# Values beside ones in one operand, later first value matmuls, and a reordered slot in a fused attention and FFN kernel

### Which function is being tuned?

```python
# x: (16, 2048, 1024) f32; 16 query heads, 4 K/V heads of width 64; causal window of 512
def attn(x, Wq, Wkv, Wproj):
    q, k, v = heads(x @ Wq.T), *split(x @ Wkv.T)
    q, k = rope(q / (norm(q) + 1e-6)), rope(k / (norm(k) + 1e-6))
    k, v = repeat(k, 4), repeat(v, 4)
    s = where((cols <= rows) & (cols > rows - 512), q @ k.T / 8, -inf)
    return (softmax(s) @ v) @ Wproj.T
x = x + layernorm(attn(layernorm(x), Wq, Wkv, Wproj))
x = x + layernorm(relu(layernorm(x) @ w1 + b1) @ w2 + b2)
```

### What was edited?

A chunk's values and a block of ones now lie side by side in VR, 128 columns for each K/V head, so one full matmul gives values and denominators of a head; head 0 has values in rows 0 to 63 of YS, head 1 in rows 64 to 127. ScalarE takes the logarithm in two parts and VectorE scales in two parts, and values are copied in two parts. A half's first value matmul is issued two steps after its scores instead of one, with four buffers for E. The projection's positions go from 6 and 7 to 5 and 6, the third LayerNorm's transposes from position 6 to position 0 of the slot, and its statistics from the next slot to position 8. FFN positions omit 0 and 5 instead of 3 and 6, and the lag is five. VectorE's masks, scaling and projection adds move accordingly.

```diff
-F_POS = (0, 1, 2, 4, 5, 7, 8, 9)
-F_LAG = 6
+F_POS = (1, 2, 3, 4, 6, 7, 8, 9)
+F_LAG = 5
+def attends_at(m):
+    return [n for n, late in ((m - 2, True), (m - 1, False)) if 0 <= n < NSTEPS and FIRST[n] == late]
+NSTEPS = STEP0[NTILES]
+TILE_OF = [i for i in range(NTILES) for _ in range(steps_of(i))]
+FIRST = [s % len(chunks_of(i)) == 0 for i in range(NTILES) for s in range(steps_of(i))]
+ENDED_AT = {half_end(k) - 1 + (3 if FIRST[half_end(k) - 1] else 2): k for k in range(2 * NTILES)}
-        VR = sb("VR", [128, 6 * 256], BF16, first)
-        E = [sb(f"E{p}", [128, 1024], BF16, first) for p in range(3)]
+        VR = sb("VR", [128, 6 * 512], BF16, first)
+        E = [sb(f"E{p}", [128, 1024], BF16, first) for p in range(4)]
...
-                if 2 <= i <= NTILES + 1:
-                    ln3_out(i - 2)
...
                 if 1 <= i <= NTILES:
                     x1_add(i - 1)
+                    ln3_out(i - 1)
...
                 for h in range(2):
-                    g = 2 * half + h
-                    e.matmul(YS[h * 64:(h + 1) * 64, 0:512],
-                             VR[:, (j % 6) * 256 + g * 64:(j % 6) * 256 + g * 64 + 64],
-                             E[n % 3][:, h * 512:(h + 1) * 512],
-                             start=(c == 0), stop=(c == len(ch) - 1), tile_position=(0, h * 64))
-                for h in range(2):
-                    ins = e.matmul(YS[h * 64:(h + 1) * 64, 512:1024], ones[:, :],
-                                   E[n % 3][:, h * 512:(h + 1) * 512],
-                                   start=(c == 0), stop=(c == len(ch) - 1), tile_position=(0, h * 64))
+                    o = (j % 6) * 512 + (2 * half + h) * 128
+                    ins = e.matmul(YS[:, h * 512:(h + 1) * 512], VR[:, o:o + 128],
+                                   E[n % 4][:, h * 512:(h + 1) * 512],
+                                   start=(c == 0), stop=(c == len(ch) - 1))
...
# TensorE, piece(i, p)
+                if p == 0 and 2 <= i <= NTILES + 1:
+                    t3_out(i - 2, max(8 * (i - F_LAG), 0))
...
-                if p in (6, 7) and 1 <= i <= NTILES:
-                    proj(i - 1, p - 6)
-                if p == 6 and 2 <= i <= NTILES + 1:
-                    t3_out(i - 2, max(8 * (i - F_LAG) + 5, 0))
+                if p in (5, 6) and 1 <= i <= NTILES:
+                    proj(i - 1, p - 5)
...
-                    if s > 0:
-                        attend(i, s - 1)
-                    elif i > 0:
-                        attend(i - 1, steps_of(i - 1) - 1)
+                    for n in attends_at(STEP0[i] + s):
+                        attend(n)
...
# ScalarE
-                e.activation(rs[k % 2][:], YS[:, 512:1024], AF.Ln)
+                e.activation(rs[k % 2][0:64, :], YS[64:128, 0:512], AF.Ln)
+                e.activation(rs[k % 2][64:128, :], YS[0:64, 512:1024], AF.Ln)
...
-                if p == 1 and 2 <= i <= NTILES + 1:
-                    rstd_of(3, i - 2)
-                if p == 8 and 1 <= i <= NTILES:
+                if p == 7 and 1 <= i <= NTILES:
                     rstd_of(2, i - 1)
...
+                if p == 8 and 1 <= i <= NTILES:
+                    rstd_of(3, i - 1)
...
+                    if STEP0[i] + s in ENDED_AT:
+                        recips(ENDED_AT[STEP0[i] + s])
...
# VectorE
-                e.tensor_copy(VR[:, o:o + 256], DK[:, 256:512])
+                slot = VR[:, (j % 6) * 512:(j % 6) * 512 + 512].rearrange("p (u w) -> p u w", u=2)
+                vals = DK[:, 256:512].rearrange("p (u w) -> p u w", u=2)
+                e.tensor_copy(slot[:, :, 0:64], vals[:, :, 0:64])
+                e.tensor_copy(slot[:, :, 192:256], vals[:, :, 64:128])
...
-                e.tensor_tensor(yT[i % 2][:, half * 512:(half + 1) * 512], YS[:, 0:512], rs[k % 2][:],
-                                OP.mult).then_inc(S["v_y"], 1)
+                for h in range(2):
+                    rows = slice(h * 64, (h + 1) * 64)
+                    ins = e.tensor_tensor(yT[i % 2][rows, half * 512:(half + 1) * 512],
+                                          YS[rows, h * 512:(h + 1) * 512], rs[k % 2][rows, :], OP.mult)
+                ins.then_inc(S["v_y"], 1)
...
                 if p == 0 and 2 <= i <= NTILES + 1:
-                    ln3_stats(i - 2)
+                    t3_out(i - 2)
...
-                if p in (6, 7) and 1 <= i <= NTILES:
-                    pj_stats(i - 1, p - 6)
-                if p == 6 and 2 <= i <= NTILES + 1:
-                    t3_out(i - 2)
-                if p == 8 and 1 <= i <= NTILES:
+                if p in (5, 6) and 1 <= i <= NTILES:
+                    pj_stats(i - 1, p - 5)
+                if p == 7 and 1 <= i <= NTILES:
                     pj_out(i - 1)
                 if p in (8, 9) and j < NTILES:
                     t2_out(j, p - 8)
+                if p == 8 and 1 <= i <= NTILES:
+                    ln3_stats(i - 1)
...
-                    if is_masked(i, s):
+                    at = positions_at(i, s)
+                    ended = ENDED_AT.get(STEP0[i] + s)
+                    if ended is not None and 5 in at:
+                        y_out(ended)
+                    if is_masked(i, s) and at[0] not in (0, 5):
                         mask(i, s)
-                    for p in positions_at(i, s):
+                    for p in at:
                         piece(i, p)
-                    if s == 0 and i > 0:
-                        y_out(2 * i - 1)
-                    if s == n // 2:
-                        y_out(2 * i)
+                        if is_masked(i, s) and p == at[0] and p in (0, 5):
+                            mask(i, s)
+                    if ended is not None and 5 not in at:
+                        y_out(ended)
```

More of the change, by code:

```diff
@@ L148, in build_nc @@
         masks = sb("masks", [128, 256], BF16, first)
-        ones = sb("ones", [128, 64], BF16, first)
         first.close()
@@ L291, in pool_program @@
                 w1_part(i)
-            for i in range(NTILES + 2):
-                if 2 <= i <= NTILES + 1:
-                    ln3_out(i - 2)
+            for i in range(NTILES + 1):
                 if i + 2 < NTILES:
@@ L376, in scores, with attend @@
                 ins.then_inc(S["p_s"], 1)
-            def attend(i, s):
+            def attend(n):
+                i = TILE_OF[n]
+                s = n - STEP0[i]
                 ch = chunks_of(i)
@@ L381, in attend @@
                 j = ch[c]
-                n = STEP0[i] + s
                 if is_masked(i, s):
@@ L454, in piece @@
                 if f is not None:
-                    ffn1(f, min(max(i - 2 + int(p > 6), 0), NTILES))
+                    ffn1(f, min(i - 1, NTILES))
             e.wait_ge(S["d_c"], 48)
@@ L472, in pe_program @@
                         piece(i, p)
-                    if s > 0:
-                        attend(i, s - 1)
-                    elif i > 0:
-                        attend(i - 1, steps_of(i - 1) - 1)
-            attend(NTILES - 1, steps_of(NTILES - 1) - 1)
+                    for n in attends_at(STEP0[i] + s):
+                        attend(n)
+            for m in (NSTEPS, NSTEPS + 1):
+                for n in attends_at(m):
+                    attend(n)
             for i in range(NTILES, NTILES + F_LAG):
@@ L525, in exps @@
                 e.wait_ge(S["p_s"], n + 1)
-                if n >= 3:
-                    e.wait_ge(S["p_av"], n - 2)
-                e.activation(E[n % 3][:, :], SS[:, :], AF.Exp, scale=0.125).then_inc(S["a_exp"], 1)
+                if n >= 4:
+                    e.wait_ge(S["p_av"], n - 3)
+                e.activation(E[n % 4][:, :], SS[:, :], AF.Exp, scale=0.125).then_inc(S["a_exp"], 1)
             def recips(k):
@@ L574, in act_program @@
                     exps(i, s)
+                    if STEP0[i] + s in ENDED_AT:
+                        recips(ENDED_AT[STEP0[i] + s])
                     for p in positions_at(i, s):
                         piece(i, p)
-                    if s == 0 and i > 0:
-                        recips(2 * i - 1)
-                    if s == n // 2:
-                        recips(2 * i)
             recips(2 * NTILES - 1)
@@ L618, in values @@
                 e.wait_ge(S["p_kv"], j + 1)
-                o = (j % 6) * 256
-                e.tensor_copy(VR[:, o:o + 256], DK[:, 256:512])
+                slot = VR[:, (j % 6) * 512:(j % 6) * 512 + 512].rearrange("p (u w) -> p u w", u=2)
+                vals = DK[:, 256:512].rearrange("p (u w) -> p u w", u=2)
+                e.tensor_copy(slot[:, :, 0:64], vals[:, :, 0:64])
+                e.tensor_copy(slot[:, :, 192:256], vals[:, :, 64:128])
             def sums(j, part):
@@ L666, in mask @@
                 e.wait_ge(S["a_exp"], n + 1)
-                e.tensor_tensor(heads(E[n % 3][:], 8), heads(E[n % 3][:], 8),
+                e.tensor_tensor(heads(E[n % 4][:], 8), heads(E[n % 4][:], 8),
```

(4 more changed lines are left out.)

### Where does the old version spend its time?

One profiled execution on the slowest core, in us unless ns is written; L12 is line 12 of the kernel. 1 busy time (PEld: TensorE's weight loads), 2 busy tenths in 40 slices (PEclk: granted clock), 3 DMA queues, 4 the chain that ended last, 5 costly groups with the idle time before them and its releaser, 6 DMA issues.

```text
span 1689.6 us, 23992 instructions; the slowest of 8 cores (1681.6 to 1689.6 us)
## 1 busy us (share of the span) xinstructions
PE 1523.9 (90%) x7888; PEld 630.3 (37%) x7888; DVE 757.3 (45%) x1426; ACT 641.1 (38%) x1081; POOL 125.5 (7%) x124
## 2 busy tenths in 40 slices
PE   2567799999999989999999999994799999999998
PEld 0222233333333333333333333342344444444443
DVE  2465655555555645555555555430013333333333
ACT  1235456565565445655555555541310000000000
POOL 2011011010110111101101010010000000000000
PEclk8678999999999999999999999997899999999999
DMA  9952122121221222212212112249454244424421
GB/s 186 165 100 75 38 72 92 63 75 63 81 95 63 75 81 94 76 64 75 101 63 76 63 67 96 65 112 184 151 197 159 106 174 175 172 90 162 176 85 51
DMA packets 35638, 175.73 MB, mean 104 GB/s; under 512 B 3984, under 2 KB 4000, under 8 KB 33088
## 3 DMA queue, kind: packets, MB, share of 16 engines
q1 hardware_dynamic: 32400, 117.98, 19.8%
q0 software_dynamic: 3120, 56.22, 14.2%
HBM read 129.61 MB, written 67.11 MB: 116 GB/s over the span
## 4 chain that ended last, share of the span: by engine, by line
PE 70%; DVE 11%; issue 5%; DMA 4%; ACT 4%; ACTq 4%; DVEq 2%; POOL 0%; SPq 0%; POOLq 0%
PE FB L433 16%; PE YS L493 13%; PE SS L493 13%; PE DQ L349 6%; PE YS L391 4%; PE DK L339 4%; PE SS L372 3%; PE DQ L410 3%; DMA hs<-sb_hst 3%; ACTq L503 3%; PE YS L396 2%; PE DQ L433 2%; DVE sb_qn L637 2%; ACT sb_E L528 2%; DMA sb_wq<-wq 2%
## 5 line engine op out<-in xcount | busy, mean ns | idle before, releaser
L433 PE MATMUL FB<-sb_ln3T,sb_w 128*128 128x512 bf16 x1856 | 441.5, 381 | 15.6 <-ACT sb_hst L544 12.7
L528 ACT ACTIVATE sb_E<-SS 128x1024 bf16<-128x1024 f32 x280 | 285.5, 1020 | 116.4 <-PE SS L372 116.1
L544 ACT ACTIVATE sb_hst<-FB,sb_b1f 128x512 bf16<-128x512 f32 x232 | 159.4, 687 | 311.3 <-PE FB L433 277.1
L433 PEld LDWEIGHTS FB<-sb_ln3T,sb_w 128*128 128x128 bf16 x1856 | 173.9, 98 | 222.4 <-issue 35.8
L502 ACT ACTIVATE sb_st<-sb_st,sb_epsc 128x1 f32<-128x1 f32 x128 | 36.9, 288 | 444.5 <-DVE sb_st L775 425.7
L349 PE MATMUL DQ<-sb_wq,sb_lnT 128*128 128x512 bf16 x512 | 124.9, 389 | 9.9 <-DMA sb_wq<-wq 9.9
L391 PE MATMUL YS<-sb_E,sb_VR 128*64 128x512 bf16 x560 | 114.9, 406 | 15.5 <-DVE sb_yT L677 15.5
L627 DVE TENSOR_REDUCE sb_st<-sb_sq 128x8 f32<-128x512 bf16 (+1 forms) x96 | 57.0, 594 | 150.3 <-ACT sb_sq L515 150.3
L667 DVE TENSOR_TENSOR sb_E<-sb_E,sb_masks 128x1024 bf16<-128x1024 bf16 x112 | 77.2, 689 | 105.3 <-ACT sb_E L528 104.0
L372 PE MATMUL SS<-sb_qT,sb_KT 64*128 64x512 bf16 x560 | 110.8, 392 | 8.4 <-ACT sb_E L528 8.4
L770 DVE TENSOR_TENSOR sb_w<-SS,sb_w 128x512 f32<-128x512 f32 x32 | 22.1, 691 | 210.8 <-PE SS L493 114.4
(11 more groups left out here) (77 smaller groups left out, 1530.5 us busy)
## 6 DMA issues: line engine op xcount, KB each, us to landing
hs<-sb_hst SPq DMA_DIRECT2D x64, 512.0 KB, 3.2
sb_xa<-x SPq DMA_DIRECT2D x32, 512.0 KB, 5.9
sb_xr<-x SPq DMA_DIRECT2D x32, 512.0 KB, 6.6
sb_w<-w POOLq DMA_DIRECT2D x8, 2048.0 KB, 46.6
x1s<-sb_xr SPq DMA_DIRECT2D x32, 512.0 KB, 2.7
sb_hb<-hs POOLq DMA_DIRECT2D x4, 4096.0 KB, 17.1
sb_w<-hs POOLq DMA_DIRECT2D x4, 4096.0 KB, 17.1
sb_w<-x1s SPq DMA_DIRECT2D x32, 512.0 KB, 4.4
```

The lines of the kernel that those rows point to most:

```text
L433: ins = e.matmul(f_bank(f)[:, :], w1[:, off:off + 128], ln3T[sup % 2][:, c * 512:(c + 1) * 512], start=(c == 0), stop=(c == 7))
L528: e.activation(E[n % 3][:, :], SS[:, :], AF.Exp, scale=0.125).then_inc(S["a_exp"], 1)
L544: e.activation(hst[b % 2][:, (f % 4) * 512:(f % 4) * 512 + 512], f_bank(f)[:, :], AF.Relu, bias=b1f[:, m:m + 1]).then_inc(S["a_f"], 1)
```

### What were the times without the change?

| what | value |
|---|---|
| median of the timed runs | 1694.55 us |
| the profiled execution: its time, its span | 1691.61 us, 1689.6 us |
| TensorE, VectorE, ScalarE, GpSimd busy | 1523.9, 757.3, 641.1, 125.5 us |
| TensorE busy from 600 to 1000 us, granted clock | 381.41 of 400 us, 1.00 |
| slot without FFN (transposes at 155.71 and 184.10 us) | 28.4 us |
| slot with FFN (K/V at 700.17 and 735.40 us) | 35.2 us |
| copy of the turned rows to lnT | 0.68 us |
| in slots without FFN, longest waits before K/V and before the projection, from 119 to 216 us | 1.86 and 1.14 us |
| tail: wait of the transpose at 1161.00 us for a FFN store's buffer | 19.09 us |

### What did the forecast say?

The prediction took TensorE as the bound in the attention slots, busy 95% from 600 to 1000 us. It summed 28 + 35 + 7 - 20 = 50 us gained, so 1645 us, range 1625 to 1668.

### Faster or slower?

Run time went up by 1.0%.

The kernel became slower: 1709.66 us (median of four runs, 1708.67 to 1709.99) against 1693.32 us, a ratio of 1.010 with a 95% interval of 1.008 to 1.012. The profiled execution took 1708.67 us, its span is 1706.7 us.

The account below looks back on a forecast made before the run.

Parts of the forecast that it names:

- 28 us of matmuls gone: TensorE's value and ones matmuls: 0.63 us a step becomes 0.53, so 0.10 us a step, 28 us over 280 steps.
- 35 us of waits gone: TensorE's waits for the turned queries (39.1 us) and for the scaled output (15.5 us): 35 us counted as gone.
- 7 us from the shorter lag: Lag five moves eight groups (13.9 us) from the tail into slot 5, which grows by about 6.8 us: 7 us gained.
- 20 us of newly uncovered waits: Slot head and step 5 lose the FFN group covering waits before K/V and projection: 0.6 us a tile, 20 us charged.
- the value matmul has a step more: A half's first value matmul, coming a step later, was to lose its 15.5 us wait for the scaled output.
- The two waits that the prediction feared: Uncovered waits before K/V and projection: if 1.86 and 1.14 us on every tile, 93 us over 31 tiles.
- ScalarE's second Ln and VectorE's second multiply find room: The doubled logarithm and multiply of the scaling were to fit on their engines; no cost was given.
- I count 35 of these 55 us as gone: TensorE's waits for the turned queries (39.1 us) and scaled output (15.5 us) were to shrink by 35 us.
- the two waits that were to go: TensorE's waits for VectorE's copy of the turned queries, 39.1 us, and for the scaled output before value matmuls, 15.5 us.

### Why was the prediction wrong?

The forecast was 1645 us, faster by about 3%; the kernel took 1709.66, slower by 1%. The prediction was a sum: 28 us of matmuls gone, 35 us of waits gone, 7 us from the shorter lag, 20 us of newly uncovered waits.

The main cause of the loss is the chain from a half's last value matmul over logarithm, exponential and multiply to the projection or to the next half's first value matmul. The change moved it one step later, behind the next step's exponential on ScalarE and, where that step does not hold the projection, behind the step's pieces on VectorE too; and it doubled two of its operations. In slots with ten steps and FFN groups it is hidden. In the slots with few steps, and in those before the FFN starts, it is not: TensorE waited 46.8 us for the scaled output, in 14 pieces of up to 7.1 us, where the value matmuls had waited 15.5 us before. With the reciprocals and the scaling put one step earlier in those slots alone, the value matmuls ahead of their step's pieces, and all work and positions left as changed, the kernel took 1667.83 us, 41.8 less, and these waits were 5.2 us. From the first tile's K/V to the ninth's, and over the four tiles after the sequence changes, the loss had been 24.0 + 20.7 us; 39.6 us of it came back there.

Step by step:

- The matmuls were sized rightly. Two pairs took 0.63 us a step, two full matmuls take 0.53. (The group of 1.74 us that the prediction set against the FFN group's 1.82 is the query group ahead of it in the step, not one after it; the sum isn't hurt.) The Trainium skill, "TensorEngine Tiling (Array Packing)", section "Key Properties", says that a change of the tiling mode drains TensorE. The trace agrees: an FFN group took 1.82 us ahead of the narrow pairs before the change, and takes 1.74 us ahead of the full value matmuls after it.
- The failed step is "the value matmul has a step more", by which the wait for the scaled output was to go. The sum has no term for that wait anywhere else: its 20 us for newly uncovered waits were for the copy of the turned rows before K/V and for the normalising of queries and keys before the projection. The prediction started from the stretch where TensorE is busy 95% of the time and let what it found stand for all 32 slots. In a full slot the step holds, and it is needed: with the first value matmul put back to one step, the kernel took 1839.9 us. In a slot of two steps, a step later means behind half of the slot's work, and the projection, moved one position ahead, comes first. So the wait, counted as falling from 15.5 us, rose to 46.8. (What the projection's new position alone costs was not tried.) The two waits that the prediction feared hardly moved: 15.6 us before K/V, where it had been 13.0, and 2.9 before the projection, where it had been 3.9.
- "ScalarE's second Ln and VectorE's second multiply find room" failed as well. The prediction gave no number for it; the busy shares before (38% and 45%) do leave room, but the two engines matter here by latency. With one logarithm and one multiply instead of two, the denominators left out, the changed kernel took 1693.19 us, 16.5 less. And in the old order the operand alone made the kernel slower, 1716.59 us against 1690.92: its waits for the scaled output went from 15.5 to 51.5 us and outweighed the shorter matmuls.
- "I count 35 of these 55 us as gone" failed as well. The wait for the turned queries did go, from 39.1 to 8.3 us. But another one took its place in the full slots: reciprocals now stand ahead of the FFN's eviction on ScalarE, and the FFN has one bank of PSUM in these slots, so its next group waits until ScalarE has emptied that bank. TensorE's waits from 280 to 1051 us, before the change:

```profile
PE DQ L361 <- DVE sb_qT L661: 21.3, 22, 2.6
PE YS L391 <- DVE sb_yT L677: 7.0, 18, 0.7
...
PE FB L433 <- ACT sb_hst L544: 1.6, 4, 0.6
```

After the change, the same stretch:

```profile
PE FB L440 <- ACT sb_hst L552: 26.7, 49, 1.8
PE DK L417 <- DVE sb_yT L688: 9.8, 2, 4.9
PE DK L349 <- DVE sb_lnT L619: 9.5, 22, 1.1
...
PE YS L403 <- DVE sb_yT L688: 4.0, 4, 2.3
```

  One step of ScalarE and TensorE in a full slot after the change shows how (timeline):

```profile
725.38 1.89 PE L440 MATMUL FB<-sb_ln3T,sb_w 128*128 128x512 bf16 x8 [0.23 <-ACT sb_hst L552]
...
727.61 0.63 ACT L544 ACTIVATE sb_rs<-sb_rs 128x512 f32<-128x512 f32 x1
...
728.60 0.67 ACT L552 ACTIVATE sb_hst<-FB,sb_b1f 128x512 bf16<-128x512 f32 x1
...
729.42 1.89 PE L440 MATMUL FB<-sb_ln3T,sb_w 128*128 128x512 bf16 x8 [1.39 <-ACT sb_hst L552]
```

  The FFN group ends at 727.27, its eviction starts at 728.60 behind the reciprocals, and the next group waits 1.39 us. In this stretch the two waits that were to go fell from 28.3 us to 4.0; the FFN's rose by 25.1, and 9.8 us of its 26.7 lie in the short slots, from 586 to 703 us. In full slots alone, from 740 to 1040 us, the two waits were 7.2 and 3.8 us before and none after; but the FFN's grew from none to 7.5 us, the one before K/V to 2.4, and that of the third LayerNorm's transposes, which use the FFN's bank, to 1.4. What went came back, so a full slot gained 1.1 us, which is about the ten steps' 0.10 us and nothing more.
- The lag's 7 us can't be separated: the stretch behind the last K/V is 9.3 us shorter, and the slot that got its FFN groups earlier, which grew from 32.7 to 34.5 us, lies in the stretch that lost 24.0. The lag alone was not tried.
- The clock was not in the sum either. Behind a wait of 4.91 us the granted clock was 0.58 over the next 6 us, and the projection took 5.9 us where at full clock it takes 3.5. Over the span the granted clock fell from 0.967 to 0.956 on the cores shown. The Trainium skill, "TensorE: Matmul & The Clock Gate", section "Part 1: The HAM clock gate (the "warmup" mystery)", says that the throttled state is the default and activity releases it; the trace agrees in that the low clock stands behind the long waits: in slots 16 and 17, which have two and four steps, the granted clock was 0.92, and 1.00 where the waits were taken away.

### What carries over to other kernels?

Before moving a dependent chain "a step later", write down what a step is in the shortest iterations, those at the head of a sequence and those before the pipeline is full; a schedule read from one full iteration says nothing about them. An engine at 40% busy still lengthens a chain with every operation that is added to it, so an operand that saves matmul time but doubles the scaling pays only where something else covers the chain. When the bottleneck's work falls and the span rises, compare the starts of one recurring instruction tile by tile: it shows in one look which iterations gained and which lost.

### What did the runs show of the hardware?

A logarithm over 64 rows of 512 takes as long as one over 128 rows (0.59 us each), and so does VectorE's multiply (0.69 and 0.68 us): splitting by rows doubles the time. Entering a pair of matmuls 64 columns wide cost TensorE 0.08 us (1.82 instead of 1.74 us for the eight matmuls ahead), in a step of about 2.7 us. Two waits of 4.9 us (the clock was full up to the first) were each followed by eight matmuls at 3.57 us instead of 1.89, and cost 2.4 and 1.9 us beyond their own length.
